# One transformer layer on eight cores: loads, projections and the first feed-forward blocks put in another order, and the residual added by the transfer

**Trace summary.** The page is one execution under the profiler, slowest core; times in us unless marked ns, Lnnn a source line. Parts: engine busy times, 40 slices in busy tenths (PEclk is TensorE's granted clock), DMA queues, the critical chain, the costliest instruction groups (busy, mean ns, idle before and its releaser), DMA issues.

```text
span 1734.4 us, 29572 instructions; the slowest of 8 cores (1722.0 to 1734.4 us)
## 1 busy us (share of the span) xinstructions
PE 1379.1 (80%) x9280; PEld 620.1 (36%) x9280; DVE 1148.4 (66%) x1728; ACT 669.0 (39%) x1234; POOL 576.3 (33%) x746
## 2 busy tenths in 40 slices
PE   0646968668787662299888899989899989899993
PEld 0223433333343231144333344434344434344441
DVE  1236757577666662579676777876787777788743
ACT  1334645445565441244331254432344422444312
POOL 2344546464565542357601420002500013400006
PEclk9968989888898886599999999999999999999996
DMA  9888779796697735389964774445754535854445
GB/s 172 163 177 206 163 176 212 176 230 157 170 212 170 182 120 158 118 233 237 240 224 156 245 246 149 149 134 211 250 207 149 175 136 195 260 196 152 135 152 170
DMA packets 213297, 319.33 MB, mean 184 GB/s; under 512 B 114928, under 2 KB 148720, under 8 KB 212848
## 3 DMA queue, kind: packets, MB, share of 16 engines
q1 hardware_dynamic: 202056, 292.78, 55.8%
q0 software_dynamic: 11088, 24.65, 9.5%
HBM read 258.65 MB, written 74.97 MB: 192 GB/s over the span
## 4 chain that ended last, share of the span: by engine, by line
PE 53%; DMA 14%; SPq 12%; DVE 9%; issue 5%; POOL 4%; ACT 2%; DVEq 0%; POOLq 0%; ACTq 0%
PE ps L701 27%; PE ps L761 12%; PE ps L591 5%; DMA dn_s<-poutb 4%; PE ps L584 3%; DMA qab<-cb_mask 3%; SPq L307 2%; DMA yld<-y_s 2%; SPq L264 2%; SPq L286 2%; PE ps L561 2%; DMA kab<-kab 1%; DVE hs L1052 1%; SPq L324 1%; DMA xin<-x 1%
## 5 line engine op out<-in xcount | busy, mean ns | idle before, releaser
L701 PE MATMUL ps<-xS,ring 128*128 128x512 bf16 x1920 | 462.7, 382 | 38.4 <-DVE cd L1174 18.4
L701 PEld LDWEIGHTS ps<-xS,ring 128*128 128x128 bf16 x1920 | 174.7, 98 | 295.6 <-issue 119.0
L761 PE MATMUL ps<-ring,hs 128*128 128x512 bf16 x960 | 220.3, 389 | 7.8 <-DVE hs L1052 7.8
L701 PE MATMUL ps<-xB,ring 128*128 128x512 bf16 x768 | 201.7, 386 | 0.0
L435 POOL TENSOR_SCALAR mvF<-mvF 128x1 f32<-128x1 f32 x32 | 24.6, 767 | 453.2 <-DVE mvF L943 451.8
L591 PE MATMUL ps<-w_o,aoT 128*128 128x512 bf16 x512 | 150.7, 448 | 9.1 <-ACT aoT L792 9.1
L882 ACT COPY gpost<-ps 128x512 f32<-128x512 f32 x96 | 56.2, 586 | 242.2 <-PE ps L701 240.1
L761 PEld LDWEIGHTS ps<-ring,hs 128*128 128x128 bf16 x960 | 95.2, 100 | 123.8 <-issue 20.4
L804 ACT ACTIVATE pex<-ps,nmx 128x64 bf16<-128x64 f32 x512 | 118.8, 335 | 21.4 <-DVE nmx L983 21.4
L584 PE MATMUL ps<-xlnT,w_q 128*128 128x512 bf16 x512 | 122.1, 382 | 1.4 <-DVE ob L963 1.0
L1091 DVE TENSOR_TENSOR hb<-gpost,sg 128x2048 bf16<-128x2048 f32 x44 | 111.0, 2523 | 0.0
(11 more groups left out here) (95 smaller groups left out, 2155.0 us busy)
## 6 DMA issues: line engine op xcount, KB each, us to landing
ring<-gu_s SPq DMA_DIRECT2D x96, 896.0 KB, 6.2
ring<-dn_s SPq DMA_DIRECT2D x48, 896.0 KB, 4.7
xin<-x SPq DMA_DIRECT2D x64, 256.0 KB, 6.4
xres<-x SPq DMA_DIRECT2D x64, 256.0 KB, 6.4
y_s<-ob SPq DMA_DIRECT2D x32, 512.0 KB, 5.2
yld<-y_s SPq DMA_DIRECT2D x32, 512.0 KB, 5.6
yres<-y_s SPq DMA_DIRECT2D x32, 512.0 KB, 6.2
y<-cd SPq DMA_DIRECT2D x64, 256.0 KB, 4.4
```

What stands on the lines that cost most here:

```text
L701: mm = pe.matmul(psap[:, bank, :], ring[:, g % NRING, w0:w0 + 128], rhs, start=(k == 0 and M not in ("M7", "M6")), stop=(k == 3), skip_gro ...
L761: mm = pe.matmul(psap[:, bank, :], lhsT, ring[:, g % NRING, r * 512:(r + 1) * 512], start=(c == 0 and M not in ("M7", "M6")), stop=(c == 1 ...
```

**Old kernel.**

- time, median of 3 runs: 1742.79 us (1741.73 to 1751.89)
- time of the profiled execution: 1735.97 us
- its span on the slowest core: 1734.4 us (cores 1722.0 to 1734.4)
- TensorE matmul busy: 1379.1 us (80%)
- VectorE busy: 1148.4 us (66%)
- ScalarE busy: 669.0 us (39%)
- GpSimd busy: 576.3 us (33%)
- first score matmul: 110.5 us
- mean granted TensorE clock of that core: 0.902

**Reference program.**

```python
def attn(x):                 # per token: 16 heads attend to each other
    q = x @ Wq + bq                                   # 1024 -> 1024
    kv = (x @ Wdown + bdown) @ Wup + bup              # 1024 -> 256 -> 2048
    att = einsum('bthd,btgd->bthg', q, k) / sqrt(64)  # 16 x 16 per token
    out = einsum('bthg,btgd->bthd', softmax(att), v)
    return out @ Wout + bout
def ffn(x):                  # 1024 -> 3072 -> 1024, weights int32 / 127
    h = silu(x @ wg.T) * (x @ wu.T)
    return h @ wd.T
x = x + layernorm(attn(layernorm(x)))
x = x + layernorm(ffn(layernorm(x)))   # x: (4, 8192, 1024) float32
```

**Patch.** The weights for values, keys and queries are requested behind the first four blocks of x, queries last and in two halves; the output weights, their bias and the first preparation steps move to around slot 0 or behind it. From the second tile on the projections of the queries come before most of those of the keys, and so do the copies and masks (`MOVE`, by slot, first tile and later ones). The first tile has an order of its own (`PROJ0`). Preparation runs from slot -2 to 120 instead of -14 to 117. The residual is added to `ob` by a transfer of GpSimd's queue with `accum_op`, and the buffer `xres` and its loads go. The eight blocks of the first feed-forward pass are loaded, normalised, transposed (jobs "F") and summed from slot 112 on, and five pieces of weights are loaded there; `f_load`, `piece`, `f_root`, `f_apply`, `f_stats` and `f_sums` are unchanged in what they compute, but defined earlier. For this the SBUF tiles are laid out anew, and `qab` and `kab` are two tiles each.

```diff
-LN1_STAT = {0: 1, 1: 10, 2: 12, 3: 13}
-LN1_LOAD_AT = {0: -2, 1: 0, 2: 7, 3: 11}
-PROJ = {0: ["L0"], 1: ["L1", "Q0"], 2: ["V0", "V1", "Q1"], 3: ["K0", "K1"],
-        4: ["K2", "K3"], 5: ["V2", "V3", "Q2"], 6: ["V4", "V5", "Q3"],
-        7: ["K4", "K5"], 8: ["K6", "K7"], 9: ["V6", "V7", "Q4"], 10: ["Q5"],
-        11: ["Q6"], 12: ["Q7"]}
+LN1_STAT = {0: 0, 1: 8, 2: 10, 3: 12}
+LN1_LOAD_AT = {0: -3, 1: 3, 2: 5, 3: 7}
+PROJ = {0: ["L0"], 1: ["L1", "Q0"], 2: ["V0", "V1", "Q1"], 3: ["Q2"], 4: ["Q3"],
+        5: ["V2", "V3", "Q4"], 6: ["V4", "V5", "Q5"], 7: ["K0", "K1"], 8: ["Q6"],
+        9: ["V6", "V7", "Q7"], 10: ["K2", "K3", "K4", "K5"], 11: ["K6"], 12: ["K7"]}
+
+PROJ0 = {0: ["L0"], 1: ["L1"], 2: ["V0", "V1", "K0"], 3: ["K1", "K2"],
+         4: ["V2", "V3", "K3"], 5: ["K4", "K5"], 6: ["V4", "V5"], 7: ["K6", "K7"],
+         8: ["V6", "V7"], 9: ["Q0", "Q1"], 10: ["Q2", "Q3"], 11: ["Q4", "Q5"],
+         12: ["Q6", "Q7"]}
+
+MOVE = {"K0": (5, 11), "K1": (8, 13), "mK": (9, 14), "Q": (13, 10), "mQ": (14, 11)}
+
+F_AT = 112
...
-        out += [(j[0], t + 1, int(j[1])) for j in PROJ.get(s, [])]
+        out += [(j[0], t + 1, int(j[1])) for j in (PROJ if t >= 0 else PROJ0).get(s, [])]
...
+    if n >= F_AT + 4 and (n - F_AT) % 2 == 0 and (n - F_AT - 4) // 2 < 8:
+        out.append(("F", 0, (n - F_AT - 4) // 2))
...
-            at = -14 + (i * 28) // 10
+            at = -2 + (i * 26) // 10
...
-                if n == FIRST + 1:
-                    for dst, src in [(bqr, cb_bq), (bdn, cb_bdn), (bk, cb_bk), (bv, cb_bv),
-                                     (bout, cb_bout)]:
+                if n == -SLOTS - 8:
...
+                if n == -SLOTS - 7:
+                    sp.dma_start(bv, cb_bv).then_inc(S["cbv"], 16)
+                if n == -4:
+                    sp.dma_start(bout, cb_bout).then_inc(S["cbo"], 16)
...
-                    if s == 5:
+                    if s == MOVE["K0"][T > 0]:
...
-                    if s == 13:
+                    if s == MOVE["Q"][T > 0]:
...
+                    if s == MOVE["mQ"][T > 0]:
+                        if T > 0:
+                            sp.wait_ge(S["p_s"], 8 * (T - 1) + 3)
...
-                if (n - 9) % 4 == 0 and 0 <= (n - 9) // 4 < NBLK:
-                    B = (n - 9) // 4
-                    if B >= 2:
-                        sp.wait_ge(S["g_add"], B - 1)
-                    for a in range(2):
-                        sp.dma_start(xres[64 * a:64 * a + 64, B % 2, :],
-                                     x_in[B * 128 + a:(B + 1) * 128:2, :]
-                                     ).then_inc(S["xr%d" % (B % 2)], 16)
-                if (n - 16) % 4 == 0 and 0 <= (n - 16) // 4 < NBLK:
-                    B = (n - 16) // 4
-                    sp.wait_ge(S["g_add"], B + 1)
+                if (n - 17) % 4 == 0 and 0 <= (n - 17) // 4 < NBLK:
+                    B = (n - 17) // 4
+                    sp.wait_ge(S["xr%d" % (B % 2)], 32 * (B // 2 + 1))
                     sp.dma_start(y1_s[B], ob[:, B % 2, :]
                                  ).then_inc(S["y1s%d" % (B % 2)], 16)
+                if n == F_AT:
+                    sp.wait_ge(S["p_job"], FREE_JOBS)
+                    sp.wait_ge(S["p_s"], F_AT // 2)
+                if n >= F_AT and (n - F_AT) % 2 == 0 and (n - F_AT) // 2 < 8:
+                    f_load((n - F_AT) // 2)
+                if n >= F_AT + 3 and (n - F_AT - 3) % 2 == 0 and (n - F_AT - 3) // 2 < NRING:
+                    g = (n - F_AT - 3) // 2
+                    sp.wait_ge(S["pout0"], prep_stored(2 * g))
+                    sp.wait_ge(S["pout1"], prep_stored(2 * g + 1))
+                    piece(g)
...
-            f_load(0)
-            f_load(1)
-            piece(0)
-            piece(1)
-            for F in range(2, 8):
-                f_load(F)
...
-                    if i == 1:
+                    root(mv1[:, i % 4, :], EPS).then_inc(S["g_rs1"], 1)
+                    if i == 3:
                         gp.dma_start(w_v, wuv_r).then_inc(S["wl_v"], 16)
-                        gp.dma_start(w_q, wq_r).then_inc(S["wl_q"], 16)
                         gp.dma_start(w_k, wuk_r).then_inc(S["wl_k"], 16)
-                    if i == 3:
-                        gp.wait_ge(S["cst"], 16 * 9)
+                        for h in range(2):
+                            gp.dma_start(w_q[:, :, h * 512:(h + 1) * 512],
+                                         wq_r[:, :, h * 512:(h + 1) * 512]
+                                         ).then_inc(S["wl_q%d" % h], 16)
+                        gp.wait_ge(S["cst"], 16 * 7)
                         gp.tensor_scalar(bq8, bqr, 0.125, None, ALU.mult
                                          ).then_inc(S["g_bq8"], 1)
-                        for k in range(3):
-                            gp.dma_start(pin[:, k, :, :], ffw_r[k]).then_inc(S["pin%d" % k], 16)
-                if n == -8:
-                    gp.dma_start(w_o, wo_r).then_inc(S["wl_o"], 16)
+                if n == -4:
+                    for k in range(3):
+                        gp.dma_start(pin[:, k, :, :], ffw_r[k]).then_inc(S["pin%d" % k], 16)
+                if n in (-2, 0, 2, 4):
+                    c = n + 2
+                    gp.dma_start(w_o[:, c:c + 2, :], wo_r[:, c:c + 2, :]
+                                 ).then_inc(S["wl_o"], 16)
+                if n >= F_AT + 2 and (n - F_AT) % 2 == 0 and (n - F_AT - 2) // 2 < 8:
+                    f_root((n - F_AT - 2) // 2)
                 if (n - 13) % 4 == 0 and 0 <= (n - 13) // 4 < NBLK:
                     B = (n - 13) // 4
                     gp.wait_ge(S["v_aga"], B + 1)
-                    root(nroot, mvA[:, B % 2, :], EPS).then_inc(S["g_rsa"], 1)
-                    nroot += 1
-                if (n - 15) % 4 == 0 and 0 <= (n - 15) // 4 < NBLK:
-                    B = (n - 15) // 4
+                    root(mvA[:, B % 2, :], EPS).then_inc(S["g_rsa"], 1)
+                if (n - 16) % 4 == 0 and 0 <= (n - 16) // 4 < NBLK:
+                    B = (n - 16) // 4
                     gp.wait_ge(S["a_lna"], B + 1)
-                    gp.wait_ge(S["xr%d" % (B % 2)], 32 * (B // 2 + 1))
-                    gp.tensor_tensor(ob[:, B % 2, :], ob[:, B % 2, :], xres[:, B % 2, :],
-                                     ALU.add).then_inc(S["g_add"], 1)
+                    for a in range(2):
+                        gp.dma_start(ob[64 * a:64 * a + 64, B % 2, :],
+                                     x_in[B * 128 + a:(B + 1) * 128:2, :],
+                                     accum_op=ALU.add).then_inc(S["xr%d" % (B % 2)], 16)
...
-            for F in range(8):
-                f_root(F)
...
+                elif kind == "F":
+                    pe.wait_ge(S["f_ln"], b + 1)
+                    for c in range(8):
+                        mm = pe.transpose(psbf[:, bank, c * 128:(c + 1) * 128],
+                                          xl2[:, b % 2, c * 128:(c + 1) * 128], ident)
...
-                    if q % 2 == 0:
-                        pe.wait_ge(S["mkQ%d" % (q // 2)], 16 * (T + 1))
+                    if q in (0, 2):
+                        pe.wait_ge(S["mkQ%d" % q], 16 * (T + 1))
+                        pe.wait_ge(S["mkQ%d" % (q + 1)], 16 * (T + 1))
...
-            for F in range(8):
-                xt(F, F)
...
+                            if U == 1 and mi == 1:
+                                for J in range(NJOB - 3, NJOB):
+                                    job_count_wait(pe, J)
...
+                if n >= F_AT + 3 and (n - F_AT - 3) % 2 == 0 and (n - F_AT - 3) // 2 < 8:
+                    f_apply((n - F_AT - 3) // 2)
+                if (n - 15) % 4 == 0 and 0 <= (n - 15) // 4 < NBLK:
+                    B = (n - 15) // 4
                     act.wait_ge(S["g_rsa"], B + 1)
                     act.activation(ob[:, B % 2, :], ob[:, B % 2, :], AF.Identity,
...
-            for F in range(8):
-                f_apply(F)
...
+                elif kind == "F":
+                    l, q = divmod(FBLOCK[b], 4)
+                    ev = dve.tensor_copy(xB[:, :, :, l, q * 128:(q + 1) * 128],
+                                         psbf[:, bank, :].rearrange(
+                                             "p (j k q) -> p j k q", j=2, k=4))
...
+                F = (n - F_AT - 4) // 2
+                if n >= F_AT + 4 and n % 2 == 0 and F < 8 and F % 2 == 1:
+                    f_sums(F // 2)
+                if n >= F_AT + 2 and n % 2 == 0 and F + 1 < 8:
+                    f_stats(F + 1)
...
-            for F in range(8):
-                f_stats(F)
-            for F in range(8):
-                f_evict(F, F)
-                if F % 2 == 1:
-                    f_sums(F // 2)
```

More of the change, by code:

```diff
@@ L1 @@
+import itertools
 import numpy as np
@@ L88 @@
 NJOB = len(JOBS)
+FREE_JOBS = max(JOB_AT[j] for n in range(FIRST, F_AT) for j in slot_jobs(n)) + 1
 SEM_NAMES = (
-    ["csa", "cst", "ones", "wl_d", "wl_k", "wl_v", "wl_q", "wl_o",
```

(197 more changed lines are left out.)

131 lines of the change are left out of this document (15 added, 116 removed).

**Outcome.** Change in run time: +1.7%.

The changed kernel takes 1775.3 us (median of four runs, 1771.4 to 1777.8), the kernel before 1744.8 us beside it. The ratio is 1.0173, with a 95% interval of 1.0145 to 1.0201: slower, where 1650 us was forecast. Times from here on are medians of the runs in which no die ran longer at a lower clock than the other. The profiled execution has a span of 1776.3 us on core 3. Every core is slower (1751.1 to 1776.3 us, against 1722.0 to 1734.4), so no single core is to blame.

The account below looks back on a forecast made before the run. Bounds differ by stage; in attention no engine is full and tiles end waiting for the query mask copy. 40 + 25 + 60 - 15 - 10 = 100 us, less some 7 for weight preparation, gave about 1650 us, between 1612 and 1700.

Parts of the forecast that it names:

- charged the transfer 10 us: Last slots: each block's accumulating transfer, waited for by SyncE a slot later, may cost 10 us.
- the new order of keys and queries: Tile ends: query moves start at slot 10, only few-piece key moves stay late; 40 of 62 us waiting goes.
- The start: Before slot 0: output weights, their bias and first preparation steps move behind it, bringing slot 0 forward by about 25 us.
- The first feed-forward blocks in the last slots: The eight-block chain of load, statistics, root and scaling filling 660 to 731 moves into the last slots, freeing about 60 us.
- The three terms: Last slots: 60 us freed by moving the chain, 15 charged for VectorE's added work, 10 for the accumulating transfers.
- The first feed-forward pass: Weight preparation falling in the first feed-forward pass was to cost some 7 us.
- its strongest way to a slower kernel: Accumulating transfers hold both output buffers, 32 blocks each wait 4 us more, ending at 1765 us; slower by over 1%: 0.04.
- removing the addition would gain little: The residual addition leaves GpSimd (2.35 us a block), which at 40.6 of 70 us busy was not the limit.

**Why the prediction was wrong.**

The prediction was 1650 us, between 1612 and 1700; measured were 1775.3 us, against 1744.8 before.

**The main cause.** The residual's accumulating transfer made the kernel slower. With GpSimd's addition put back, and with it the scaling and the store one slot earlier, as before, the kernel took 1713.6 us in place of 1775.3, 61.7 us less and 1.9% faster than the kernel before (ratio 0.9814). The prediction charged the transfer 10 us, and only in the last slots. That is the term that failed most. What the slot alone is worth was not tried; the transfer and its slot were always changed together. Of the 125 us between forecast and result it makes 52; the 40 us expected of the new order of keys and queries, which didn't come, are the next.

**Why it costs that much.** The transfer isn't slow for a transfer: each of its two halves lands 6.2 us after its issue (median), and the plain loads of the same rows of x that it replaces took 6.4. But the plain load was issued six slots ahead of the addition, off the path, and only the 2.35 us addition lay between the scaled block and its store. Now the two halves lie there, and three things multiply their time:

- It is issued late. GpSimd runs it behind the roots for x of the same slot, which wait for VectorE's statistics; the new statistics slots (0, 8, 10, 12) fall on the slots of the transfer (every fourth) three times in four, the old ones (1, 10, 12, 13) once. From the end of the scaling to its issue it took 7.1 us, the mean of the 32 blocks, against 1.9 us when the transfer alone was put into the kernel before. The slots show it: over the first 20 blocks the mean is 18.9, 7.2 and 8.2 us in slots 0, 8 and 12, and 2.5 in slot 4, where no statistics meet it; in the kernel before with the transfer alone it is 5.7 us in slot 12, the one that meets, and 2.8, 0.6 and 1.1 in slots 0, 4 and 8. Issuing it ahead of the roots took the time from 1775.3 to 1730.5 us, 45 of the 62. With the transfer alone in the kernel before, where one slot in four meets, it cost only 17 us (ratio 1.0100).
- SyncE, which runs its queue in order, stood behind it for 271.5 us to issue the store, and held back the loads and copies that follow. With four buffers, a store three slots later took 33 us off (1756.4 to 1723.6), and this wait fell from 241.3 to 47.3 us.
- Two output buffers turn round too slowly: VectorE stood 161.4 us before a buffer, against 9.3. Four buffers took 19 us off (1775.3 to 1756.4).

These gains overlap: 45 us, and 52 us for four buffers with the late store, are together more than the 62. The DMA engines' load isn't the main cause: the fourth tile's DMA share fell from 0.82 to 0.76, and with four buffers and the late store the same transfers ran in 1723.6 us.

The waiting also has a second price. In the six middle tiles TensorE was busy 340.9 us, at a granted clock of 0.83, with the matmuls that took 325.5 us at 0.87 with GpSimd's addition. That is 15 of the 57 us that these tiles lost to the transfer.

**Queries before keys: 40 us expected, nothing came.** The argument was that the slow query copies leave the end of the tile, and only the cheap key copies stay. But the wait changed its name only. TensorE waited 70.6 us in eight waits for the query mask, 64.4 of them in the seven later tiles; after, it waited 74.3 us in seven for the key mask, and 66.3 us with GpSimd's addition. Copies of the keys land 6.4 us (median) after their issue with GpSimd's addition, and the mask must wait for the copy; in the run with GpSimd's addition one copy was issued at 152.5 us, its mask at 159.0, and the first score matmul of that tile ran at 164.3. Either way a copy and then a mask stand in a row at the end of the tile. With the old order put back the times were 1713.0 against 1713.6 us (GpSimd's addition) and 1776.1 against 1775.3 us (transfer).

**The start: 25 us expected, 15 came, and part was given back.** The first score matmul runs at 95.9 us in place of 110.5. It waits 19.2 us for the query mask there, where it waited 6.2: the query weights are now requested last, and the first tile's own order makes its queries last. That this took the missing 10 us is read from the wait and was not tried. With GpSimd's addition, so with nothing else in the way, the first tile took 68.0 us in place of 60.7: 7.3 of its 14.2 us went again. The wait for a mask at its end is 12.9 us in place of 9.0, and the output weights and preparation steps that the start no longer loads are loaded there; that these are the cause was not tried.

**The first feed-forward blocks in the last slots: right in its sum.** The prediction had -60 + 15 + 10 = -35 us for this stretch. From the first score matmul of the last tile to the first feed-forward matmul it took 101.6 us in place of 133.4, -31.8; with GpSimd's addition, where the 10 us for the transfer fall away and -45 was to be expected, -39.1. The three terms weren't measured one by one. This is the part of the change that pays.

**The first feed-forward pass: 7 us expected, 14 to 21 lost.** It took 281.5 us (274.9 with GpSimd's addition) in place of 260.6. The chain of waits runs through the stores of the prepared down weights in both kernels, and that preparation still begins only when the last block is stored. Before, that was long ahead of the pass: the first preparation load was issued at 676.1 us, the pass began at 730.4. Now it lies behind the pass's start: the pass began at 748.5 us, its first preparation load lies at 764.2 us on the chain.

```profile
760.81 2.63 DMA y_s<-ob
...
764.17 6.21 DMA pinb<-ffw_r
...
779.91 7.32 DMA dn_s<-poutb
...
792.25 5.53 DMA dn_s<-poutb
```

The first piece of prepared down weights was loaded 138.3 us after the pass began; it is now 156.3 us, and 151.0 with GpSimd's addition. Those 18.0 and 12.7 us are most of the 20.9 and 14.3 us lost. No run took this apart, so the cause is read from the traces and not shown.

**The sum.** With GpSimd's addition the terms are -14.2 +7.3 +3.9 -39.1 +14.3 +2.7 = -25.1 us of span; the transfer adds 57.0 in the middle tiles and some 10 elsewhere. The prediction had the mechanism as its strongest way to a slower kernel (transfers that hold both output buffers, 1765 us) and gave a slower kernel a chance of 0.04. It read from GpSimd, busy 40.6 of 70 us, that removing the addition would gain little, which is right, and did not follow the block from the scaling to the free buffer, where the transfer, issued 7.1 us late, takes the place of 2.35 us: from the end of the scaling to the landing of the store it was 10.6 us before, 11.9 with GpSimd's addition in the changed kernel, and 19.5 after (means of 32 blocks).

**What to carry to other kernels.**

Before an operation is handed to a transfer, ask what stands between its producer and the next consumer: a 2.35 us addition on an engine with room was replaced by over 6 us of transfer in series, and a late issue, an in-order queue and two buffers turned that into 62 us. If such a transfer is used, issue it first in its slot, or let the queue that waits for it come by later and give it more buffers; in this kernel 1730.5 us came from the first alone and 1723.6 us from the other two. Neither reached the 1713.6 us of the plain addition. And when a late copy is swapped for another copy at the same place, price the new one by its issue and landing, not by its number of pieces.

**What was not expected of the hardware.**

- Accumulating didn't make a transfer land later: 256 KB from x into SBUF landed in 6.2 us (median) with the addition and in 6.4 us without it. But it took more of the DMA engines. Against the same kernel with GpSimd's addition, the software queue's share rose from 10.0% of 1709.2 us to 15.7% of 1776.3, 108 us of all 16 engines, while the hardware queue, which gave up the same 16.8 MB, fell from 57.5% to 50.8%, 80 us. Whether the accumulation or the other queue makes the difference, no run separates.
- It hardly freed GpSimd. Issuing the two halves takes it 1.74 us a block on average, where the addition took 2.35 us.
- The same transfer cost 17 us in one kernel and 62 us in another; most of the difference, 45 us, was where it stood in GpSimd's program order.
